# Two attention layers over 32 sequences: late row scores in one run, weighings in five groups

**Trace summary.** The page is one execution under the profiler, slowest core; times in us unless marked ns, Lnnn a source line. Parts: engine busy times, 40 slices in busy tenths (PEclk is TensorE's granted clock), DMA queues, the critical chain, the costliest instruction groups (busy, mean ns, idle before and its releaser), DMA issues.

```text
span 1539.0 us, 50661 instructions
## 1 busy us (share of the span) xinstructions
PE 1495.2 (97%) x20548; PEld 1063.8 (69%) x20548; DVE 1063.5 (69%) x2787; ACT 1115.6 (72%) x2501; POOL 919.2 (60%) x1036
## 2 busy tenths in 40 slices
PE   4799999999999999999999999999999999999998
PEld 2477667777667777667777667777667776667775
DVE  7776777666777676777666777666777666767653
ACT  4577777777777777777777777777777777777764
POOL 4365656655656655656665656665666655666643
PEclk8799999999999999999999999999999999999999
DMA  5533343332343332343332343332343332343311
GB/s 153 134 68 66 61 80 73 67 71 63 64 80 71 69 71 64 63 80 67 73 71 60 66 80 65 74 72 61 65 80 64 76 71 56 69 81 61 66 26 40
DMA packets 167208, 109.34 MB, mean 71 GB/s; under 512 B 82058, under 2 KB 166146, under 8 KB 166978
## 3 DMA queue, kind: packets, MB, share of 16 engines
q1 hardware_dynamic: 166978, 106.12, 33.8%
HBM read 21.32 MB, written 3.67 MB: 16 GB/s over the span
## 4 chain that ended last, share of the span: by engine, by line
PE 94%; DVE 3%; ACT 1%; issue 1%; DMA 0%; POOL 0%; ACTq 0%; POOLq 0%
PE proj L535 16%; PE proj L521 16%; PE ops L629 12%; PE proj L664 6%; PE sps L600 6%; PE sps L605 6%; PE ops L622 5%; PE proj L547 5%; PE sps L606 5%; PE mps L574 3%; PE mps L469 3%; PE mps L561 3%; PE proj L486 2%; PE sps L574 1%; DVE mx L1137 1%; PE ops L486 1%
## 5 line engine op out<-in xcount | busy, mean ns | idle before, releaser
L1357 POOL TENSOR_TENSOR KA<-k,KA 64x375 f16<-64x375 f32 x512 | 469.7, 917 | 319.8 <-ACT k L869 292.3
L926 ACT ACTIVATE prob<-sps 128x448 f32<-128x448 f32 (+1 forms) x768 | 392.6, 538 | 87.3 <-PE sps L600 55.8
L1137 DVE TENSOR_REDUCE mx<-mps 112x1 f32<-112x375 f32 x576 | 288.4, 542 | 168.4 <-PE mps L574 113.4
L868 ACT ACTIVATE KA<-proj 64x375 f16<-64x375 f32 x512 | 244.3, 477 | 148.2 <-PE proj L521 145.1
L1137 DVE TENSOR_REDUCE mx<-sps 112x1 f32<-112x375 f32 x448 | 222.7, 539 | 19.7 <-PE sps L574 19.7
L629 PE MATMUL ops<-V,prob 128*64 128x65 f32 (+3 forms) x6144 | 199.7, 222 | 0.0
L629 PEld LDWEIGHTS ops<-V,prob 128*64 128x64 f32 (+3 forms) x6144 | 186.5, 130 | 13.9 <-issue 6.3
L605 PE MATMUL sps<-qA,KA 128*128 128x112 f16 x1536 | 191.7, 213 | 2.6 <-ACT prob L926 1.3
L606 PE MATMUL sps<-qB,KB 128*128 128x112 f16 x1536 | 190.6, 213 | 0.0
L605 PEld LDWEIGHTS sps<-qA,KA 128*128 128x128 f16 x1536 | 146.5, 98 | 31.6 <-issue 9.6
L521 PE MATMUL proj<-ctxh,wh 128*128 128x375 f16 x512 | 167.2, 326 | 0.5 <-ACT k L869 0.5
(11 more groups left out here) (136 smaller groups left out, 3155.7 us busy)
## 6 DMA issues: line engine op xcount, KB each, us to landing
KB<-KA SPq DMA_DIRECT2D x64, 384.0 KB, 5.3
qA<-qh SPq DMA_DIRECT2D x128, 112.0 KB, 2.5
K<-kh SPq DMA_DIRECT2D x64, 192.0 KB, 5.1
ctx<-in_ctxT SPq DMA_DIRECT2D x32, 375.0 KB, 6.0
q<-qh SPq DMA_DIRECT2D x64, 112.0 KB, 3.0
KR<-kh SPq DMA_DIRECT2D x128, 48.0 KB, 2.0
K<-kl SPq DMA_DIRECT2D x32, 192.0 KB, 5.4
x<-in_x SPq DMA_DIRECT2D x32, 112.0 KB, 2.2
```

Source lines behind the costliest of these rows:

```text
L868: nc.scalar.activation(KA[r, 2 * t + half, 0:S], bank[r, 0:S], ACT.Copy)
L926: nc.scalar.activation(prob[0:rows, u % NPROB, :], sps[0:rows, u % 2, 0:G], ACT.Exp, scale=SCALE1 if layer else SCALE0).then_inc(exp_done[ ...
L1137: nc.vector.tensor_reduce(mx[layer][0:T, at:at + 1], bank, AX.X, ALU.max).then_inc(max_done[layer], 1)
L1357: nc.gpsimd.tensor_tensor(out, a, hi, ALU.subtract).then_inc(done, 1)
```

**Starting point.**

| | before |
|---|---|
| median of 3 runs | 1541.24 us (1540.56 to 1541.49) |
| the profiled execution's own time | 1540.73 us |
| its span | 1539.0 us |
| mean granted TensorE clock | 0.989 |
| PE busy | 1495.2 us (97%) |
| DVE, ACT, POOL busy | 1063.5 (69%), 1115.6 (72%), 919.2 us (60%) |
| chain that ended last | PE 94%, DVE 3%, ACT 1%, issue 1% |

**Computes.**

```python
# layer 0: layer norm, ternary weights, head size 16
xn = layer_norm(x, ln_gamma, ln_beta)
q, k, v = xn @ bit_quant(Wq).T + bq, context @ bit_quant(Wk).T + bk, context @ bit_quant(Wv).T + bv
probs = softmax(einsum('bqhd,bkhd->bhqk', q, k) * SCALE)
x = x + (einsum('bhqk,bkhd->bqhd', probs, v).reshape(B, T, C) @ bit_quant(Wo).T + bo)
# layer 1: RMS norm, head size 64
q, k, v = (x * rsqrt(var + EPS) * norm_w) @ wq, ctx @ wk, ctx @ wv
attn = softmax(einsum('bhqd,bhkd->bhqk', q, k))
out = x + einsum('bhqk,bhkd->bhqd', attn, v) @ wo
```

**Patch.** The last four row scores of layer 1 (heads 12 to 15) run together at the place of the first two, with heads 12 and 13 in the two banks of ops and 14 and 15 in those of mps. TensorE's order in the body is changed so that the weighings stand in five groups: four units of layer 0, four of layer 0, four of layer 0 with the first two of layer 1, five of layer 1, five of layer 1. The scores, projections and transposes between them are moved, and the order of ScalarE's and VectorE's work is changed with them. The core of the diff:

```diff
+        def row_bank1(h):
+            if h < 12:
+                return row_bank(h % 4)
+            return ops[0:T, h - 12, 0:S] if h < 14 else mps[0:T, h - 14, 0:S]
...
             def weigh(layer, u, b, with_layer0=False):
...
+                if layer == 0 and u in (0, 6) and b > 0:
+                    pe.wait_ge(max_done[1], b * H - H + 13 + u // 6)
...
-            def late_rows1(first, b):
+            def late_rows1(b, m):
                 if b is not None:
-                    rows1(range(first, first + 2), b)
+                    if m is not None:
+                        taken(pe, "V0.2", m)
+                        pe.wait_ge(max0_read, m + 1)
+                    rows1(range(12, H), b)
...
-                def w1(u):
+                def w1(first, end):
                     if b is not None:
-                        for i in range(u, u + 4):
+                        for i in range(first, end):
                             weigh(1, i, b, n is not None)
...
                 v1(3, 0)
-                late_rows1(12, b)
+                late_rows1(b, n)
                 s0(2)
                 v1(3, 1)
                 s0(3)
                 v1(4, 0)
                 s0(4)
-                late_rows1(14, b)
+                s0(5)
                 w0(0)
-                s0(5)
                 s0(6)
                 v1(4, 1)
                 if b is not None:
                     transpose_max1(b)
                 s0(7)
-                s0(8)
                 v1(5, 0)
                 if m is not None:
                     transpose_x(0, m)
+                s0(8)
                 s0(9)
                 w0(4)
                 s0(10)
...
                 v1(5, 1)
                 s1(0)
                 s1(1)
+                k1(0, (0,))
                 w0(8)
+                w1(0, 2)
 
                 s1(2)
+                s1(3)
                 if m is not None:
                     queries0(m)
-                s1(3)
-                k1(0, (0,))
                 s1(4)
-                k1(0, (1,))
-                s1(5)
-                w1(0)
-                s1(6)
                 if m is not None:
                     pe.wait_ge(ctx_split, m + 1)
                     key_tile0(0, m, 1 - parity)
+                s1(5)
+                k1(0, (1,))
+                s1(6)
+                w1(2, 7)
+                if b is not None and n is not None:
+                    project_out0(n)
                 s1(7)
+                s1(8)
                 if m is not None:
                     key_tile0(1, m, 1 - parity)
-                s1(8)
-                if n is not None:
+                if b is None:
                     project_out0(n)
                 s1(9)
                 if m is not None:
                     value_tile0(0, m, 1 - parity)
-                w1(4)
                 s1(10)
                 k1(1, (0,))
                 s1(11)
                 k1(1, (1,))
+                if b is not None:
+                    transpose_out(0, b)
                 if n is not None:
                     transpose_x(1, n)
-                if b is not None:
-                    transpose_out(0, b)
-                w1(8)
+                w1(7, 12)
...
# ScalarE: transposed_x(0) after exponential 9 of layer 0 (was 8); in layer 1, key_tile0
# after 5 and 8 (was 6 and 7), output0 after 2 and 4 (was 2 and 3), K1.0 after 6 (was 4)
# VectorE: normalise1(0) ahead of key_tile0(0); key_tile0(1) after statistics(1)
```

More of the change, by code:

```diff
@@ L253, in build @@
         N_CONST_DMA = 8 + 4 + 1 + 1
-        QUADS = 12
         ROWS1 = tuple(range(8)) + (10, 11, 8, 9) + tuple(range(12, H))
@@ L573, in rows1 @@
                     r = slice(64 * (h % 2), 64 * (h % 2) + 64)
-                    pe.matmul(row_bank(h % 4 if h < QUADS else h % 2), qh1[r, h // 8, h % 8 // 2, :], KA[r, h, 0:S],
+                    pe.matmul(row_bank1(h), qh1[r, h // 8, h % 8 // 2, :], KA[r, h, 0:S],
                               start=True, stop=True, tile_position=(64 * (h % 2), 0)).then_inc(max_full[1], 1)
@@ L966, in body @@
                         row_max1(b)
-                    if u == 8 and m is not None:
+                    if u == 9 and m is not None:
                         transposed_x(0, m)
@@ L979, in body @@
                             split_ctx_hi(m, 1 - parity)
-                        if u == 6:
+                        if u == 5:
                             key_tile0(0, m)
-                        if u == 7:
+                        if u == 8:
                             key_tile0(1, m)
[L984 to L988, removed]
+                    if b is None and u == 3:
+                        w1_part(2)
+                    if n is not None and u in (2, 4):
+                        output0(u // 4, n)
+                    if b is not None and n is not None and u == 6:
                         key_tile(1, 0, 1.0, 0.0, n)
@@ L995, in body @@
                     key_tile(1, 1, 1.0, 0.0, n)
+                if b is not None:
+                    output1(0, b)
                 if n is not None:
                     transposed_x(1, n)
+                if m is not None:
+                    values0(1, m)
                 if b is None:
                     w1_part(3)
[L1000 to L1003, removed]
                 if n is None:
@@ L1133, in row_max @@
                     at = ROWS1[i]
-                    bank = row_bank(at % 4 if i < QUADS else at % 2)
+                    bank = row_bank1(at)
                 else:
@@ L1275, in body @@
                     queries0_hi(m)
+                if b is not None:
+                    normalise1(0, b)
                 if m is not None:
                     key_tile0(0, m)
+                if b is None:
                     key_tile0(1, m)
-                if b is not None:
-                    normalise1(0, b)
                 if n is not None:
@@ L1283, in body @@
                     statistics(1, n, parity)
+                if b is not None and m is not None:
+                    key_tile0(1, m)
                 if b is not None:
```

**Estimate beforehand.** TensorE's chain of matmuls without idle time, about 46 us a batch, was taken as the bound. Savings of 0.34 us in 31 bodies, 10.5 us, less 1 to 2 us of waits, gave 1532 us, range 1524 to 1543.

**Effect.** New time over old: 1.0053, so slower.

The changed kernel takes 1549.36 us (1548.48 to 1551.74, 5 runs) against 1541.49 us (1540.56 to 1541.97, 5 runs) for the kernel before in the same comparison: ratio 1.0053, 95% interval 1.0038 to 1.0068. It is 0.5% slower; 1532 us was forecast.

A forecast was written before the change was run, and what follows sets the result against it.

The forecast's parts named there:

- catching up: ScalarE idles about 1.4 us as the third layer 1 score is delayed, then catches up; 1 to 2 us returns as waits.
- the one on waits: In the new order, TensorE waits for ScalarE's late exponentials, costing 1 to 2 us of the saving.
- The two savings that it named: Per body on TensorE: 0.14 us from joining layer 1's last row scores, 0.2 us from making six weighing groups five.
- The late row scores: Layer 1's last row scores: two runs of two cost about 0.78 us, one of four 0.55; 0.14 us a body saved.
- The weighings: Six groups made five saves one group's filling, draining and entry, less a form change: 0.2 us of 0.1 to 0.35.
- a fill and drain of 0.3: Four layer 1 units take 2.01 us, streaming estimated at 1.7, so some 0.3 us a group is filling and draining.
- an entry of 0.09: Time TensorE spends entering a group of matmuls after its neighbour, read at the row scores and assumed for weighings: 0.09 us.
- the strongest way to slower: TensorE waits for one exponential (0.54 us) in every body beyond today's waits, losing 0.2 us more than saved: 1547 us.

**Why the prediction was wrong.**

**Main cause.** The forecast was 0.34 us less in each of some 31 loop bodies, minus 1 to 2 us for catching up, 1532 us; the kernel took 1549.36. The step that failed is the one on waits: the forecast let TensorE wait for ScalarE's exponentials alone, and put the chain from layer 0's output projection to layer 1's normalised input at nothing, though the change moves both its ends. That chain became longer than the work that covers it, and TensorE waited 0.4 us in every body for the input. With the transposes of that input reading a tile that was ready anyway, the changed kernel took 1539.44 us; with the reciprocal root of that input computed 0.45 us earlier and one VectorE task moved, nothing else, it took 1539.31 us. In both the usual body fell from 46.36 to 45.94 us.

That is 0.32 us under the 46.26 of the kernel before, close to the forecast's 0.34, but in part by luck. The two savings that it named came to 0.14 and 0.09. A wait of 0.23 us that layer 0's queries had for their input went as well, which it did not name, and a new wait for an exponential and a longer step of the projection took 0.16 back.

**Why that wait arises.** Count from the start of layer 0's output projection, whose result gives layer 1's input. Before, TensorE had 5.13 us of other work up to the transposes, 2.01 of it a group of four weighings, and the input was ready after 4.47. The change puts the projection behind a group of weighings instead of ahead of one. More scores and key work follow it now, and the other transposes (0.39) come first, so that 4.87 us of work are left; and the chain takes 5.11 us. The transposes start 0.15 us after the input is ready, which makes 5.26 against 4.87, the 0.39 that they are late. The projection and the transposes before, and the projection after (the transposes stand at 754.63):

```profile
746.36 0.60 PE L650 MATMUL proj<-wt,o 128*112 128x256 f16 x4
...
751.49 0.36 PE L494 MATMUL mps<-ident,xn 112*128 112x112 f32 x2
```

```profile
749.37 0.64 PE L657 MATMUL proj<-wt,o 128*112 128x256 f16 x4
```

These are the chain's last links in the kernel before, VectorE and ScalarE:

```profile
749.13 0.15 DVE L1089 TENSOR_SCALAR small<-small 112x1 f32<-112x1 f32 x1
...
749.79 0.16 DVE L1097 TENSOR_TENSOR small<-small 112x1 f32<-112x1 f32 x1
...
750.48 0.35 DVE L1104 TENSOR_SCALAR xn<-x,small 112x256 f32<-112x256 f32 x1
```

```profile
749.32 0.20 ACT L900 ACTIVATE small<-small 112x1 f32<-112x1 f32 x1 [1.39 <-DVE small L1089]
749.55 0.20 ACT L902 ACTIVATE small<-small 112x1 f32<-112x1 f32 x1
```

and here the same links after the change, with GpSimd's op beside them:

```profile
751.50 0.15 DVE L1100 TENSOR_SCALAR small<-small 112x1 f32<-112x1 f32 x1
752.17 0.42 DVE L1082 CAST kh<-k 128x375 f16<-128x375 f32 x1 [0.51 <-ACT k L880]
752.51 0.16 DVE L1167 RECIPROCAL rcp<-ops 112x4 f32<-112x4 f32 x1
752.71 0.42 DVE L1169 TENSOR_TENSOR on<-ops,rcp 112x256 f32<-112x256 f32 x1
753.05 0.54 DVE L1108 TENSOR_TENSOR small<-small 112x1 f32<-112x1 f32 x1
...
754.13 0.35 DVE L1115 TENSOR_SCALAR xn<-x,small 112x256 f32<-112x256 f32 x1
```

```profile
751.48 0.66 ACT L880 ACTIVATE k<-mps,bkp,gam 128x375 f32<-128x375 f32 x1
752.04 0.53 ACT L937 ACTIVATE prob<-sps 128x448 f32<-128x448 f32 x1
...
752.70 0.20 ACT L913 ACTIVATE small<-small 112x1 f32<-112x1 f32 x1
```

```profile
752.73 0.85 POOL L1371 TENSOR_TENSOR kl<-k,kh 128x375 f16<-128x375 f32 x1 [0.35 <-DVE kh L1082]
```

Before, ScalarE sat idle and took the root at once, 0.47 us from variance to root (749.28 to 749.75). After, a key copy and an exponential stand ahead of it, and it takes 1.25 (751.65 to 752.90). From root to normalised input it was 1.08 us and is 1.58, mainly because the first product (L1108) ends only when GpSimd's subtraction does: 0.54 us instead of 0.16. It also starts 0.15 us behind the root instead of 0.04. The projection's result is picked up 0.65 us sooner than before, which gives back part. Moving the VectorE task alone gained nothing (1551.03 us), since the root still came late enough for the product to meet GpSimd; with the root earlier too the wait went. Whether the root alone would have done isn't shown.

**The late row scores: right by the body.** The forecast put a run of four in place of two of two at 0.14 us a body. By the starts in the timeline the steps concerned went from 1.28 to 1.14 us, and with that part of the change alone a body lasted 0.15 less. The kernel took 1538.59 us against 1541.66, less of a gain than the bodies': in the last stretch, TensorE's wait for the transfer of the row scores' maxima grew from 1.10 to 2.65 us, and it is 1.97 in the whole change. The forecast had nothing for it.

**The weighings: mis-sized.** The forecast gave one group fewer 0.2 us, for a fill and drain of 0.3 and an entry of 0.09. Four units take 2.01 us and five 2.48, so a unit is 0.47, streaming four takes 1.88 where the forecast had 1.7, and the cost of a group is 0.13, not 0.3. The two units that follow directly on layer 0's take 1.08 (742.07 to 743.15 below), which is 2 x 0.47 + 0.14: the change from layer 0's form (32 columns wide) to layer 1's (64) costs as much as a group's edge. The twelve layer 1 weighings together take 6.04 us before and after; only the entry of 0.09 was saved. The Trainium skill, TensorEngine Tiling (Array Packing), section Tiling Modes, says that changing the tiling mode drains TensorE; by that rule, counting changes of form instead of groups, nothing but the entry is to be had, and the trace agrees.

```profile
742.07 1.15 PE L636 MATMUL ops<-V,prob 128*64 128x65 f32 x32
743.15 0.22 PE L610 MATMUL sps<-qA,KA 128*128 128x112 f16 x1
...
746.89 2.55 PE L636 MATMUL ops<-V,prob 119*64 119x65 f32 x80
```

Starts count here: the five units at 746.89 are followed by the projection at 749.37, 2.48 later.

**ScalarE's catching up: there, and larger than forecast.** The forecast expected waits of 1 to 2 us in all, and named an exponential that is waited for in every body as the strongest way to slower. That wait exists, but it is 0.12 us a body: about 3.6 us in all, over the 1 to 2 forecast, and far from the 0.54 a body that this path needed to reach 1547 us. The time did come near that figure, but by another path than the one named.

**A second, smaller cost, not foreseen.** The second key tile of layer 0 is made later in the body, so the transfer of its rows is issued by SyncE from 752.6 on for row scores at 757.4; before, it was from 747.2 for 754.2. It comes in four parts, issued 0.6 us apart. A part usually lands 2.0 us after its issue, sometimes 3.7, in both kernels; only after the change does the late one hold TensorE, 2.6 us in five bodies of the profiled execution. That it is this transfer is read from the trace. With a full-height value tile moved ahead of those row scores to cover it, every body took 0.13 us more and the kernel 1550.86 us, so the price of this wait alone isn't shown by a run.

Of the last two-layer body's 1.0 us, 0.42 is the same wait for the normalised input: in both runs without it that body takes 45.89 us instead of 46.31. The rest of it wasn't taken apart by a run. In the stretch behind it, 1.5 us longer in all, the wait for the maxima's transfer is 0.87 us longer; the run with the late row scores alone has it too, so it comes with them and not with the regrouping. The other differences in that stretch weren't taken apart.

**What to carry to other kernels.**

When one engine's order is changed, list the chains that leave it and come back, and for each one compare the work left between leaving and return with the length of the chain in the new order, including what now queues ahead of it on the small engines. A margin of 0.66 us on one such chain, which the change used up, decided this change, not the groups that it merged. And count changes of tile form, not groups: two groups of different forms set side by side save only the entry between them.

**What the runs showed of the hardware.**

A VectorE product of one element a partition, with both inputs in SBUF, took 0.15 us alone and 0.54 to 0.67 us when GpSimd's subtraction of 128 x 375 was running. In 30 bodies of the changed kernel it took 0.54 us and ended 0.01 to 0.02 us after the subtraction. The Trainium skill, SBUF — State Buffer, section SBUF: two separate sides, describes a port pair that VectorE and GpSimd share as an exclusive lock, which a VectorE op with two SBUF inputs must have against a GpSimd op that reads SBUF; this trace agrees, and shows that even an op of one element a partition waits for all that is left of GpSimd's.

The key rows' transfers, each 48 KB, landed 1.8 to 3.8 us after issue in the kernel before, median 2.0, and 1.8 to 3.7, median 2.0, in the changed one. The Trainium skill, DMA: Bandwidth & Descriptors, section Anatomy of one DMA — SWDGE (gpsimd) path, gives about 2.0 us of fixed cost for a transfer issued by GpSimd; these are issued by SyncE, and their median is near that figure. In this kernel the median would have fitted under the work that covers it; the long landings were what TensorE waited for.
